# Softmax sums as extra columns of the value matmul in a windowed-attention block

## The diff under test

The value matmul of a pair of heads has 32 columns of stationary data for itself: 16 value channels, and two columns of ones (one for each head), that give the sums. Each pair writes columns of PV of its own, in the order row of the window, window, column of the window (49 for each window, in runs of 7). The matmuls with `ones` go. VectorE turns PV in blocks of 32 by 32 into `by_query`, inverts two sums for each query, multiplies, and turns the quotients back into `oT`. The rows are held in rolled order in SBUF, so the two copies of edges go, and each load and store becomes two (53 and 3 columns of the image). The next stage's matmuls into PV wait for the first block transpose (`pv_read`) in place of the division.

```diff
-                perm[img * IMG + (WS * ww + j + SHIFT) % IMG, (ww * 2 + img) * WS + j] = 1
+                perm[img * IMG + WS * ww + j, (ww * 2 + img) * WS + j] = 1
...
-        inv = sb("inv", [128, SLOT // 2])
-        oT = [sb(f"oT{i}", [128, WS, OTW]) for i in range(2)]
+        by_query = sb("by_query", [128, 2, BLOCKS, BLOCK])
+        inv = sb("inv", [128, 2, BLOCKS, 2])
+        divided = sb("divided", [128, BLOCKS, 2, PHD])
+        oT = [sb(f"oT{i}", [128, WS + 1, TOK]) for i in range(2)]
...
+        edges = ((0, SHIFT, IMG - SHIFT), (IMG - SHIFT, 0, SHIFT))
+
         def load(sp, rows, j):
             j %= BUFS
             for row, t, n in rows:
                 for img in range(2):
-                    sp.dma_start(X[j][IMG * img:IMG * img + IMG, t:t + n, :],
-                                 xr[:, bass.ds(in_range(row + IMG * img, n), n), :]).then_inc(x_in[j], 16)
+                    for at, col, width in edges:
+                        sp.dma_start(X[j][IMG * img + at:IMG * img + at + width, t:t + n, :],
+                                     xr[col:col + width, bass.ds(in_range(row + IMG * img, n), n), :]
+                                     ).then_inc(x_in[j], 16)
...
-            for e in range(2):
-                for odd_pair in range(2):
-                    left = PHD * odd_pair + HD * e
-                    last = dve.memset(ones[HALF * e:HALF * e + N, odd_pair, left:left + HD], 1.0)
-
             dve.wait_ge(scratch_out, 32)
             for i in range(2):
-                dve.memset(vb[i][:], 0.0).then_inc(blocks_set, 1)
+                dve.memset(vb[i][:], 0.0).then_inc(blocks_zeroed, 1)
+            dve.wait_ge(blocks_zeroed, 2)
+            for i in range(2):
+                for e in range(2):
+                    blocks = vb[i][HALF * e:HALF * e + N].rearrange("p w (h c) -> p (w h) c", c=BLOCK)
+                    dve.memset(blocks[:, :, PHD + e:PHD + e + 1], 1.0).then_inc(blocks_set, 1)
...
-            def invert_sums(group):
-
-                dve.reciprocal(inv[:], PV[:, SLOT // 2:SLOT]).then_inc(den_inverted, 1)
-
-            def heads_out(g, unit, group, o):
-
-                dve.wait_ge(den_inverted, group + 1)
-                shape = "p (w m i j) -> p m w i j"
-                pv = PV[:, 0:SLOT // 2].rearrange(shape, w=2, m=2, i=WS)
-                per = inv[:].rearrange(shape, w=2, m=2, i=WS)
-                for img in range(2):
-                    left = IMG * img + SHIFT + 2 * WS * g
-                    dst = o[:, :, left:left + 2 * WS].rearrange("p i (w j) -> p w i j", w=2)
-                    last = dve.tensor_tensor(dst, pv[:, img], per[:, img], ALU.mult)
-                if g < GROUPS - 1:
-                    last.then_inc(heads_done, 1)
-                    return
-                last.then_inc(heads_written, 1)
-                dve.wait_ge(heads_written, unit + 1)
-
-
-                dve.tensor_copy(o[:, :, 0:SHIFT], o[:, :, IMG:IMG + SHIFT]).then_inc(edge_moved, 1)
-                dve.wait_ge(edge_moved, unit + 1)
-                dve.tensor_copy(o[:, :, IMG:IMG + SHIFT], o[:, :, TOK:TOK + SHIFT]).then_inc(heads_done, 1)
+            def turn_heads(group):
+
+                pv = bass.AP(PV, 0, [[512, 128], [SLOT // 2, 2], [1, BLOCKS * BLOCK]])
+                dve.transpose(by_query[:].rearrange("p b n c -> p b (n c)"), pv).then_inc(pv_read, 1)
+
+            def divide_heads(g, group, o):
+
+                dve.wait_ge(pv_read, group + 2)
+                dve.reciprocal(inv[:], by_query[:, :, :, PHD:PHD + 2]).then_inc(sums_inverted, 1)
+                dve.wait_ge(sums_inverted, group + 1)
+                for b in range(2):
+                    dve.tensor_tensor(divided[:, :, b].rearrange("p n (e d) -> p n e d", e=2),
+                                      by_query[:, b, :, 0:PHD].rearrange("p n (e d) -> p n e d", e=2),
+                                      inv[:, b].unsqueeze(3).to_broadcast([128, BLOCKS, 2, HD]),
+                                      ALU.mult).then_inc(heads_divided, 1)
+                dve.wait_ge(heads_divided, 2 * group + 2)
+                left = 2 * WS * g
+                tokens = o[:].rearrange("p i (m x) -> p i m x", m=2)[:, :, :, left:left + 2 * WS]
+                dve.transpose(tokens.rearrange("p i m (w j) -> p i w m j", j=WS),
+                              divided[:].rearrange("p n b c -> p (n b c)")).then_inc(heads_written, 1)
...
-                        invert_sums(group)
-                        heads_out((g - 1) % GROUPS, u4 + (j + 1 if g else j), group, oT[(j if g else j - 1) % 2])
+                        turn_heads(group)
+                        divide_heads((g - 1) % GROUPS, group, oT[(j if g else j - 1) % 2])
...
-                for p in range(2):
-                    for cg in range(4):
-                        mm(PV[32 * cg:32 * cg + 32, SLOT // 2:SLOT].rearrange("p (w q) -> p w q", w=GW),
-                           ones[0:ROWS_USED, p, :], tiles[:, cg, :, p, :], start=(p == 0), stop=(p == 1))
                 for w in range(GW):
                     for p in range(2):
+                        cols = PV[:, SLOT // 2 * p:SLOT // 2 * (p + 1)].rearrange("m (i w j) -> m w i j", i=WS, j=WS)
                         for cg in range(4):
-                            left = 2 * PHD * (2 * cg + p) - PHD * p
-                            last = mm(PV[32 * cg:32 * cg + 32, N * w:N * w + N],
-                                      vb[j % 2][0:ROWS_USED, GW * g + w, left:left + 2 * PHD],
-                                      tiles[:, cg, w, p, :], start=(p == 0), stop=(p == 1))
+                            last = mm(cols[32 * cg:32 * cg + 32, w],
+                                      vb[j % 2][0:ROWS_USED, GW * g + w, BLOCK * (2 * cg + p):BLOCK * (2 * cg + p + 1)],
+                                      tiles[:, cg, w, p, :], start=True, stop=True)
                 last.then_inc(pv_full, 1)
...
-                        wait_apart(pe, heads_done, group + 1)
+                        wait_apart(pe, pv_read, group + 1)
                         turn_maxima((g + 1) % GROUPS)
                         weigh_values(j if g else j - 1, (g - 1) % GROUPS, group)
                         if g == 0:
                             fc1(s, (j,), (0, 1))
                         if g == 1:
-                            pe.wait_ge(heads_done, s * UG + (4 * j + 2))
+                            pe.wait_ge(heads_written, s * UG + (4 * j + 1))
```

More of the change, by code:

```diff
@@ L56 @@
 ROWS_USED = HALF + N
-OTW = TOK + 4
+BLOCK = 32
+BLOCKS = 7
 PHD = 2 * HD
@@ L139, in swin_program @@
     LAST = NS * UG
-    STORED = 80
+    STORED = 144
     with ExitStack() as ctx:
@@ L171, in swin_program @@
         bias_max = sb("bias_max", [128, 4, ROWS, PAIR], BF16)
-        ones = sb("ones", [128, 2, 32])
         X = [sb(f"X{i}", [TOK, WS, C]) for i in range(BUFS)]
@@ L207, in swin_program @@
         bias_full, bias_copied, blocks_set = sem("bias_full"), sem("bias_copied"), sem("blocks_set")
+        blocks_zeroed = sem("blocks_zeroed")
         scratch_out, bias_in, bias_ready = sem("scratch_out"), sem("bias_in"), sem("bias_ready")
@@ L217, in swin_program @@
         maxima_turned, shift_set = sem("maxima_turned"), sem("shift_set")
-        pv_full, heads_done = sem("pv_full"), sem("heads_done")
-        den_inverted = sem("den_inverted")
-        heads_written, edge_moved = sem("heads_written"), sem("edge_moved")
+        pv_full, pv_read = sem("pv_full"), sem("pv_read")
+        sums_inverted, heads_divided, heads_written = sem("sums_inverted"), sem("heads_divided"), sem("heads_written")
         stats_done = [sem(f"stats_done{i}") for i in range(2)]
@@ L227, in swin_program @@
                                                              ("sp", nc.sync))}
+        mneg_set = sem("mneg_set")
         x_biased, x2_biased = sem("x_biased"), sem("x2_biased")
@@ L316, in store @@
                 for img in range(2):
-                    sp.dma_start(outr[:, bass.ds(in_range(row + IMG * img, n), n), :],
-                                 X2[j][IMG * img:IMG * img + IMG, t:t + n, :]).then_inc(y_out[j], 16)
+                    for at, col, width in edges:
+                        sp.dma_start(outr[col:col + width, bass.ds(in_range(row + IMG * img, n), n), :],
+                                     X2[j][IMG * img + at:IMG * img + at + width, t:t + n, :]
+                                     ).then_inc(y_out[j], 16)
         def hot(order, part):
@@ L392, in _ @@
             for j in range(BUFS):
-                sp.wait_ge(y_out[j], STORED + 128 * NS)
-                sp.wait_ge(x_in[j], 64 * (2 * NS + 1 if j < BUFS - 1 else 2 * NS))
+                sp.wait_ge(y_out[j], STORED + 256 * NS)
+                sp.wait_ge(x_in[j], 128 * (2 * NS + 1 if j < BUFS - 1 else 2 * NS))
         @block.gpsimd
@@ L508, in _ @@
             parts_out(0, ("front", "Kb"), 1, 1, 0)
-            act.wait_ge(blocks_set, 2)
+            act.wait_ge(blocks_set, 4)
             v_out(0, ("front", "Va"), 0, 0)
```

(33 more changed lines are left out.)

## The program it belongs to

```python
h = layernorm(x, norm1_g, norm1_b)
h = roll(h, (-3, -3), axis=(1, 2))                 # then cut into 8 x 8 windows of 49 tokens
q, k, v = split_heads(windows(h) @ qkv_w + qkv_b)
attn = softmax(q * SCALE @ k.T + bias[head] + MASK[window])
ow = (attn @ v) @ proj_w + proj_b
x = x + roll(unwindow(ow), (3, 3), axis=(1, 2))
x = x + gelu(layernorm(x, norm2_g, norm2_b) @ fc1_w + fc1_b) @ fc2_w + fc2_b
```

## Where the time went without the edit

| | before |
|---|---|
| median of three runs | 4818.78 us (4813.6 to 4823.01) |
| the profiled execution, its own time | 4810.5 us |
| its span | 4808.7 us |
| granted TensorE clock, mean | 0.989 |
| busy: PE / PEld / DVE / ACT / POOL | 95% / 71% / 81% / 62% / 49% |
| chain that ended last: PE / DVE / issue | 76% / 16% / 6% |
| DMA, mean | 26 GB/s |

### One profiled run, no edit

How to read it: one execution, slowest core, us unless ns; L and a number is a source line. 1 busy time by engine, 2 the same in 40 slices (tenths; PEclk the granted TensorE clock), 3 DMA queues, 4 the chain that set the end, 5 groups by cost and what they waited for, 6 DMA issues and landing times.

```text
span 4808.7 us, 226465 instructions
## 1 busy us (share of the span) xinstructions
PE 4563.7 (95%) x97193; PEld 3397.7 (71%) x97193; DVE 3913.3 (81%) x8804; ACT 2993.6 (62%) x4390; POOL 2344.7 (49%) x2336
## 2 busy tenths in 40 slices
PE   3999999999999999999999999999999999999999
PEld 0777777767777777777777777777777777677777
DVE  2888888888788788888878888888887888888886
ACT  0666666666666666666666666666666666666665
POOL 1455445545545544544544554554554454454454
PEclk9999999999999999999999999999999999999999
DMA  1000000000000000000000000000000000000000
GB/s 52 16 23 27 23 27 26 23 27 27 24 26 27 23 26 24 27 27 23 26 23 26 25 25 26 25 25 27 25 25 27 23 27 23 27 27 23 27 27 26
DMA packets 224767, 124.16 MB, mean 26 GB/s; under 512 B 19066, under 2 KB 223242, under 8 KB 223370
## 3 DMA queue, kind: packets, MB, share of 16 engines
q1 hardware_dynamic: 219634, 107.88, 7.9%
q10 hardware_dynamic: 4106, 1.17, 0.1%
HBM read 57.31 MB, written 51.69 MB: 23 GB/s over the span
## 4 chain that ended last, share of the span: by engine, by line
PE 76%; DVE 16%; issue 6%; ACTq 1%; DVEq 0%; POOL 0%; DMA 0%; ACT 0%; POOLq 0%
PE GB L853 18%; PE GB L845 16%; PE AT L809 9%; PE PV L827 6%; PE PV L821 6%; PE GB L764 5%; DVE mneg L619 5%; PE GB L747 5%; PE AT L786 4%; DVE inv L634 3%; PE AT L805 3%; DVE probs L610 3%; DVE X L664 3%; PE AT L797 3%; PE PV L771 1%
## 5 line engine op out<-in xcount | busy, mean ns | idle before, releaser
L492 ACT ACTIVATE probs<-probs 113x784 f32<-113x784 f32 x1024 | 878.7, 858 | 1311.8 <-DVE probs L610 1301.2
L404 POOL TENSOR_TENSOR rstd<-vareps,minus_half 112x7 f32<-112x7 f32 x259 | 389.0, 1502 | 2369.1 <-DVE vareps L603 2369.1
L407 POOL TENSOR_SCALAR xn<-X,moments,rstd 112x128 f32<-112x128 f32 x1813 | 1412.6, 797 | 54.8 <-POOL rstd L404 54.8
L610 DVE TENSOR_TENSOR probs<-AT,bias 113x784 f32<-113x784 f32 x1024 | 949.0, 969 | 241.9 <-PE AT L809 241.9
L619 DVE TENSOR_REDUCE mneg<-AT 113x16 bf16<-113x784 f32 x1028 | 951.7, 967 | 59.3 <-DVE X L664 28.6
L853 PE MATMUL GB<-w,gT 128*112 128x128 f32 x7280 | 862.4, 276 | 3.4
L853 PEld LDWEIGHTS GB<-w,gT 128*112 128x112 f32 x7280 | 809.5, 177 | 39.3 <-ACT hT L457 30.5
L845 PE MATMUL GB<-h2T,w 128*128 128x448 f32 (+1 forms) x2080 | 773.0, 515 | 1.1 <-ACT h2T L462 1.1
L634 DVE RECIPROCAL inv<-PV 128x196 f32<-128x196 f32 x513 | 704.0, 1372 | 1.0 <-PE PV L827 1.0
L499 ACT ACTIVATE gT<-GB,bias 128x448 f32<-128x448 f32 (+1 forms) x1040 | 579.7, 587 | 76.4 <-PE GB L845 54.7
L845 PEld LDWEIGHTS GB<-h2T,w 128*128 128x128 f32 x2080 | 369.5, 191 | 257.3 <-ACT gT L499 78.8
(11 more groups left out here) (63 smaller groups left out, 5074.2 us busy)
## 6 DMA issues: line engine op xcount, KB each, us to landing
X<-in_x SPq DMA_DIRECT2D x262, 112.0 KB
out_dram<-X SPq DMA_DIRECT2D x256, 112.0 KB
X<-in_x SPq DMA_DIRECT2D x262, 84.0 KB
out_dram<-X SPq DMA_DIRECT2D x256, 84.0 KB
first_hot<-k_hot SPq DMA_DIRECT2D x2, 1200.5 KB
vb<-k_hot SPq DMA_DIRECT2D x2, 384.5 KB
w<-in_L_conv_fc_w ACTq DMA_DIRECT2D x2, 256.0 KB
bias_scratch<-vb SPq DMA_DIRECT2D x2, 150.1 KB, 2.8
```

Of the source, the lines that this page charges most:

```text
L407: last = pool.tensor_scalar(dst[:, t, :], src[:, t, :], moments[i][:, t, 0:1], rstd[i][:, t:t + 1], ALU.subtract, ALU.mult)
L492: nc.scalar.activation(tile, tile, ACT.Exp).then_inc(probs_ready, 1)
L610: dve.tensor_tensor(probs[g % 2][0:ROWS_USED, strips, cols].rearrange("p r (w c) -> p r w c", c=PAIR), AT[0:ROWS_USED, strips, cols].rearr ...
```

## On the chip

The edit cost 5.8% of the run time.

The changed kernel takes 5097.24 us (median of four runs, 5095.69 to 5097.59); the kernel before, on the same chip, 4819.60 us (median of four). The ratio is 1.0575, with a 95% interval of 1.0559 to 1.0591: 277.6 us slower, where about 195 us less was forecast.

What follows compares the result with a forecast made beforehand. TensorE was taken to bound three of four stages, VectorE's chain g = 1. 0.67 + 0.44 + 0.6 - 0.15 = 1.56 us a unit, times 128 is 200 us less: 4625 us predicted, range 4540 to 4720.

Steps and rivals of the forecast that it cites:

- the doubled transfers are far from the chain: Loads and stores, each split in two: claimed to lie far from the chain, with no term in the sum.
- the start of the kernel and its end don't change: Outside the 128 units: claimed no change, so only 1.56 us a unit, times 128, counts.
- TensorE gains 0.67 us in g = 2: Stage g = 2: removing the matmuls with the ones should show its whole 0.67 us on the chain.
- g = 0 and g = 3 gain 0.6 and 0.44 us: Stages g = 0 and g = 3: VectorE's idle time allows about 0.6 us, the biased scores some 0.44 us.
- the prediction's own limit: Stage g = 3: maxima matmuls began at 2408.70 us, their biased scores were read at 2408.26, so 0.44 us to gain.
- VectorE's new chain costs 0.15 us more, all of it in g = 1: VectorE: 1.80 us a group goes, about 1.95 us comes in; g = 1 grows 0.15 us, its TensorE saving falling into slack.
- The two transposes and the reciprocal: VectorE's new chain: block transposes of 448 and 224 elements estimated at 0.62 and 0.39 us, 28 reciprocals at 0.34 us.
- the two products: VectorE's new chain: two products of 112 elements, estimated at 0.50 us.
- the 1.71 us a unit that the prediction gave TensorE: TensorE's gains a unit: 0.67 us in g = 2, 0.44 in g = 3, about 0.6 in g = 0.
- slow block transposes: VectorE's float32 block transposes at a third of the rate: 1.4 us more a group, 5060 us; slower had chance 0.08.

## Review

### Why the prediction was wrong

**Main cause: the split of the transfers, which the prediction put aside as far from the chain.** It said that "the doubled transfers are far from the chain" and put them at nothing, without a look at how long a transfer of 53 columns would hold the queue. The change stores and loads 56 columns as 53 and 3. Splitting the transfers of the kernel before in the same way and changing nothing else took 5097.87 us, the same as the changed kernel's 5097.24. Splitting them as 52 and 4 took 4827.14 us, against 4820.38 without a split. In the changed kernel a 53-column transfer was issued in 0.25 us, but the issue of the 3-column one right behind it then lasted 3.1 to 5.2 us. That held SyncE's queue for 37.5 us a unit, with units 38.1 us apart. With 52 and 4 columns eight transfers together took 3.63 us, and with 48, 5 and 3 columns (4798.34 us in all) a 3-column transfer was issued in 0.25 us. Loads then arrive late: VectorE waited 347 us in all for rows of x, where no such wait was in its list before, and the chain that ended last runs 87% through SyncE's queue. Of the 286 us between the two profiled executions, 240 lie between the first scores and the last (38.15 us a unit on average against 36.29), 20 ahead of the first scores (147.5 us against 127.7) and 27 behind the last ones (71.6 us against 44.8). So "the start of the kernel and its end don't change" did not hold either.

What the runs show is that 53 is slow and 52, 56, or 48 with 5 are not. The records of the single packets of 512 bytes show why. In the kernel before, between 1000 and 4500 us, SyncE's transfers had no packet in flight for 86% of the time, and up to 16 and more at once in the rest. In the changed kernel there was exactly one in flight for 81.5% of the time, two for 16.5% and none for 0.7%; splitting the transfers of the kernel before gives the same shares. So the packets of a 53-column transfer go nearly one after another. The wide pieces of a unit are 2 x 2 x 371 = 1484 runs of 512 bytes (two images, loads and stores, 53 columns by 7 rows), 0.76 MB, in 38.1 us: 26 ns a run and 20 GB/s, where the median packet takes 27 ns. Cut as 52 and 4 a unit holds the queue for about 7.3 us, a fifth of that, and whole for 3.9 to 4.5 us. Which DMA engine a packet ran on isn't in these traces. The Trainium skill, "DMA: Bandwidth & Descriptors", section "Why a DMA increments its semaphore by 16 and not by 1", says that a transfer is dealt to k engines, the largest number up to 16 that divides the slowest dimension of both sides. By that rule 56 columns use 14 engines, 52 use 13, 48 use 16, and 53, a prime, a single one. Every run here agrees with it, and so does the single packet in flight; no run here has a wide piece whose k would lie between 1 and 13. The mean load hid this: DMA was busy 7.5% of 16 engines' time after and 7.9% before, and the rate went from 26 to 24 GB/s.

How long the stages took, in us, as the mean over the 128 units of each profiled execution, from the first matmul that adds the turned maxima (`AT<-shift`) to that of the next stage:

| | g = 0 | g = 1 | g = 2 | g = 3 | unit |
|---|---|---|---|---|---|
| kernel before | 9.65 | 8.82 | 9.38 | 8.44 | 36.29 |
| changed kernel | 9.54 | 11.41 | 8.75 | 8.45 | 38.15 |
| changed kernel, transfers of whole 56 columns (so without the rotation of the rows), the whole-column kernel | 9.59 | 9.09 | 8.97 | 8.45 | 36.10 |
| kernel before without the sums' matmuls | 9.61 | 8.81 | 8.96 | 8.44 | 35.82 |
| whole-column kernel, one exponential cut short in g = 0 and g = 3 | 9.01 | 8.97 | 8.96 | 7.84 | 34.78 |

The transfers' cost lies in g = 1, 11.41 us against 9.09 with whole transfers. The whole-column kernel leaves that cost out and so tests the other steps.

**Step: TensorE gains 0.67 us in g = 2. Right in kind, too large.** The quickest third of the units gave just that, 8.33 us against 9.00. Over all units it was 0.41 us (8.97 against 9.38), and 0.42 us with only the sums' matmuls left out. What takes up the gain in the other units isn't shown.

**Step: g = 0 and g = 3 gain 0.6 and 0.44 us. Wrong: next to nothing was gained.** The prediction checked only VectorE's idle time and the wait for the biased scores, and left out ScalarE, at 62% busy. In the whole-column kernel the typical (median) g = 0 took 9.16 us and the typical g = 3 8.12 us, the same as before; the means changed by -0.06 and +0.01 us. ScalarE's timeline in g = 0, kernel before (this g = 0 began at 2413.33 us):

```profile
2415.54 1.74 ACT L492 ACTIVATE probs<-probs 113x784 f32<-113x784 f32 x2 [3.94 <-DVE probs L610]
2417.30 1.28 ACT L499 ACT_TABLE_LOAD   x1
2418.59 4.55 ACT L499 ACTIVATE gT<-GB,bias 128x448 f32<-128x448 f32 x8
```

The whole-column kernel, where g = 0 began at 2400.71 us:

```profile
2402.92 1.74 ACT L501 ACTIVATE probs<-probs 113x784 f32<-113x784 f32 x2 [3.95 <-DVE probs L623]
2404.68 1.28 ACT L508 ACT_TABLE_LOAD   x1
2405.97 4.54 ACT L508 ACTIVATE gT<-GB,bias 128x448 f32<-128x448 f32 x8
```

Both end 9.80 us after the stage began, within 0.01 us. The chain is scores, bias addition on VectorE, two exponentials, table load, GELU, and TensorE's fc1 needs the banks that GELU frees. It starts with the stage's scores, so it doesn't move when matmuls behind the scores go away. TensorE reached fc1 earlier and waited there. TensorE's timeline, whole-column kernel:

```profile
2405.13 1.02 PE L851 MATMUL GB<-h2T,w 128*128 128x448 f32 x2
2406.66 3.28 PE L851 MATMUL GB<-h2T,w 128*128 128x448 f32 x10 [0.50 <-ACT gT L508]
```

Cutting one exponential short in just these two stages confirms it: g = 0 fell by 0.58 us and g = 3 by 0.61 (table above), and the kernel took 4622.32 us against 4788.20.

In g = 3 the prediction's own limit was mis-sized as well: the maxima matmuls began 3.42 us into the stage in the kernel before and 3.20 us into it with whole transfers, 0.14 us after VectorE had read the scores. So the biased scores left 0.22 us to gain and not 0.44. Even that was lost to ScalarE, which empties the banks for the turned rows. TensorE's timeline of g = 3 in the kernel before (stage begun at 2405.21 us) and in the changed kernel with whole transfers (begun at 2427.54):

```profile
2408.63 0.52 PE L786 MATMUL AT<-bias_max,rows 49*64 49x392 bf16 x8
...
2410.53 2.88 PE L853 MATMUL GB<-w,gT 128*112 128x128 f32 x24
```

```profile
2430.74 0.52 PE L796 MATMUL AT<-bias_max,rows 49*64 49x392 bf16 x8 [0.39 <-DVE probs L623]
...
2432.86 2.87 PE L859 MATMUL GB<-w,gT 128*112 128x128 f32 x24
```

The half of fc2 (the last line of each) began 5.32 us after the stage in both.

**Step: VectorE's new chain costs 0.15 us more, all of it in g = 1.** Right in kind, half the size. The two transposes and the reciprocal came within 0.02 us of the estimates. The Trainium skill, "Vector Engine (DVE) Microarchitecture Reference", section "The reshape front-end and per-opcode configuration", has the transpose sustain one element a cycle in each lane. The slope in this trace, 1.02 ns an element, agrees with such a steady rate: VectorE's copy of 21 elements and its addition of 784, 0.18 and 0.93 us, give 0.98 ns. In the whole-column kernel it was 2.08 us from the first of these instructions to the addition of the residual (2413.31 to 2415.39), against 1.75 before (2425.94 to 2427.69), and g = 1 grew from 8.82 to 9.09 us on average. The two products of that stage:

```profile
2414.35 0.67 DVE L656 TENSOR_TENSOR divided<-by_query,inv 128x112 f32<-128x112 f32 x2
```

The term that was too small is the two products: 0.67 us in g = 1, where 0.50 was estimated and other stages show 0.46. Why they are slower in this stage isn't shown.

**The sum without the transfers.** -0.06 us in g = 0, +0.27 in g = 1, -0.41 in g = 2, +0.01 in g = 3: -0.19 us a unit, and 128 times that is -24 us. The profiled executions differ by 23 us and the medians by 32. With only the sums' matmuls left out the kernel took 4754.43 us against 4814.30, 60 us less. Of the 1.71 us a unit that the prediction gave TensorE, those 60 us are 0.47. So even without the split the time would have been 4788 us, outside the range of 4540 to 4720. (The prediction's own terms give 4819 - 200 = 4619 us, and it said 4625.)

**The slower way that was named, slow block transposes, is not what happened.** They cost 0.64 and 0.41 us.

The lower clock, 0.951, is no cause of its own: the kernel before with the 53-column split had 0.977 and ended within 1 us of the changed one.

### What to carry to other kernels

Before a transfer is cut, look at the number of partitions in each piece: in the kernel before, splitting off 3 of 56 cost 277 us and splitting off 4 cost 7, and in the changed kernel 48 + 5 + 3 keeps the rolled rows and is 0.5% faster than the kernel before. The mean share of the DMA engines doesn't warn of it; the queue of the issuing engine in the timeline does, though the long issue there is that of the transfer behind the slow one. And when work is taken from the busiest engine, look in each stage for the other chains that start at the same point (here scores, bias, exponential, GELU, bank): beside a 95% busy TensorE there was a second chain as long as its own in two stages of four.

### What the runs showed of the hardware that was not expected

- A transfer of 53 partitions of 512-byte runs is issued in 0.25 us, but the next one on the same queue, of 3 partitions, is held for 3.1 to 5.2 us. One of 52 with its companion of 4 takes about 0.9 us together (3.63 us for eight).
- With 53-column transfers one packet of 512 bytes was in flight for 81.5% of the time and two for 16.5%, about 26 ns each; with whole 56-column ones the packets went in bursts of up to 16 and more.
- 24 transfers a unit instead of 8 cost 10 us in all, 4798.34 against 4788.20.
- Two kernels of different compute, both with the 53-column transfers, ended at 5097.24 and 5097.87 us: the transfers set the pace of everything.
